# Clearing only the border cells of three padded image buffers

### Which function is being tuned?

```python
x = x + _L0_conv_ref(_ln_c(x), ...)
...
offset = jnp.clip(_conv(x, off_w, off_b), -max_off, max_off)   # 3x3, padding 1
mask = 2.0 * jax.nn.sigmoid(_conv(x, mask_w, mask_b))
y = _deform_conv(x, offset, mask, proj_w, proj_b)
```

### What was edited?

The three memsets over whole padded buffers become 18 memsets: for each buffer the first and the last row (both images, all three shifts), and for the left and the right shift one column each in each image. The interior cells are no longer cleared; the stage's copies write them.

```diff
             nc.gpsimd.memset(zero[:], 0.0).then_inc(s_const, 1)
             for pad in (pad_hi, pad_lo, pad_b):
-                last = nc.gpsimd.memset(pad[:], 0.0)
+                for y in (0, HP - 1):
+                    nc.gpsimd.memset(pad[:, :, :, y, :], 0.0)
+                for u in range(2):
+                    for kx, x in ((0, 0), (2, W - 1)):
+                        last = nc.gpsimd.memset(pad[:, u, kx, 1:1 + H, x:x + 1], 0.0)
             last.then_inc(s_const, 1)
```

### What did one profiled run look like?

How to read it: one execution, slowest core, us unless ns; L and a number is a source line. 1 busy time by engine, 2 the same in 40 slices (tenths; PEclk the granted TensorE clock), 3 DMA queues, 4 the chain that set the end, 5 groups by cost and what they waited for, 6 DMA issues and landing times. The chain is left out here.

```text
span 2795.1 us, 51959 instructions
## 1 busy us (share of the span) xinstructions
PE 2248.9 (80%) x16355; PEld 1636.7 (59%) x16356; DVE 1960.4 (70%) x4901; ACT 1350.5 (48%) x2920; POOL 1016.0 (36%) x922
## 2 busy tenths in 40 slices
PE   4727777777777605999999999997997697788898
PEld 3626666666666503667767767765666464455555
DVE  7879777787787695677677776765856576344576
ACT  2425555555555443566666666653332552444432
POOL 2057777777777464000000000004300476000376
PEclk9759888788888857999999999998877899899999
DMA  7778888888888536534445445432100464555343
GB/s 234 228 229 284 288 288 289 288 288 287 286 290 290 191 101 153 104 88 105 95 95 106 87 102 105 88 68 67 37 0 0 118 151 137 124 134 130 100 117 111
DMA packets 323643, 439.20 MB, mean 157 GB/s; under 512 B 137831, under 2 KB 246312, under 8 KB 323562
## 3 DMA queue, kind: packets, MB, share of 16 engines
q1 hardware_dynamic: 265194, 186.47, 27.9%
q0 software_dynamic: 58368, 251.71, 27.7%
HBM read 334.32 MB, written 75.83 MB: 147 GB/s over the span
## 5 line engine op out<-in xcount | busy, mean ns | idle before, releaser
L511 POOL DMA_INDIRECT dfm_gath<-corner_table,dfm_idx x387 | 410.4, 1060 | 257.5 <-SPq L461 139.8
L535 DVE SCALAR_TENSOR_TENSOR dfm_samp<-dfm_gath,dfm_wt,dfm_samp 128x192 f32<-128x192 f32 x1161 | 416.6, 415 | 93.3 <-ACT dfm_samp L562 84.2
L1218 DVE TENSOR_TENSOR ffn_hf<-ffn_hf,ffn_coef 128x512 f32<-128x512 f32 x384 | 267.9, 698 | 253.2 <-ACT ffn_hf L1134 229.8
L1054 PE MATMUL ffn_out<-w_dh,ffn_hh 128*128 128x192 f16 x1536 | 379.1, 247 | 20.6 <-DVE ffn_hl L1225 13.2
L1054 PE MATMUL ffn_out<-w_dh,ffn_hl 128*128 128x192 f16 x1536 | 378.8, 247 | 0.0
L1054 PE MATMUL ffn_out<-w_dl,ffn_hh 128*128 128x192 f16 x1536 | 378.8, 247 | 0.0
L644 PE MATMUL dfm_y<-dfm_wconv,dfm_sampT 128*128 128x192 f32 (+1 forms) x1204 | 281.8, 387 | 116.0 <-ACT dfm_sampT L573 116.0
L1134 ACT ACTIVATE ffn_hf<-ffn_up 128x512 f32<-128x512 f32 x384 | 229.1, 597 | 294.8 <-PE ffn_up L1042 292.2
L644 PEld LDWEIGHTS dfm_y<-dfm_wconv,dfm_sampT 128*128 128x128 f32 (+1 forms) x1204 | 238.3, 227 | 135.6 <-ACT dfm_sampT L573 125.3
L1961 POOL MEMSET w_ubl<- 64x4608 f16 x1 | 3.9, 3933 | 821.6 <-POOLq L84 821.6
L562 ACT ACTIVATE dfm_samp<-dfm_gath,dfm_wt 128x192 f32<-128x192 f32 x387 | 174.3, 455 | 260.8 <-DMA dfm_gath<-corner_table,dfm_idx 233.7
(11 more groups left out here) (435 smaller groups left out, 5623.4 us busy)
## 6 DMA issues: line engine op xcount, KB each, us to landing
ffn_coef<-comb_by_expert SPq DMA_DIRECT2D x256, 256.0 KB, 5.8
corner_table<-all_y SPq DMA_DIRECT2D x32, 768.0 KB, 6.9
slot_out<-moe_y SPq DMA_DIRECT2D x39, 384.0 KB, 2.9
all_x<-in_x SPq DMA_DIRECT2D x16, 768.0 KB, 9.2
dfm_gath<-corner_table,dfm_idx POOLq DMA_INDIRECT x387, 4.5
token_rows<-ffn_row SPq DMA_DIRECT2D x16, 384.0 KB, 2.8
token_rows<-moe_ring SPq DMA_DIRECT2D x16, 384.0 KB, 2.8
out<-all_x SPq DMA_DIRECT2D x16, 384.0 KB, 2.8
```

Source lines behind the costliest of these rows:

```text
L511: nc.gpsimd.indirect_dma_start(out=gath[t % BUF][:, n, :], out_offset=None, in_=table, in_offset=bass.IndirectOffsetOnAxis(ap=idx[:, t, n: ...
L535: last = nc.vector.scalar_tensor_tensor(out=s, in0=gath[u][:, n, c * C:(c + 1) * C], scalar=wt[:, u, n, c:c + 1], in1=s, op0=ALU.mult, op1 ...
L1054: last = nc.tensor.matmul(ps_o[j // 2][:, (j % 2) * C:(j % 2 + 1) * C], a[:, s, tok], b[:, n, :], start=(n == 0 and m == 0 and j % 2 == 0) ...
L1218: v.tensor_tensor(hf[:, n % HB], hf[:, n % HB], coef[:, load_of[n], :], ALU.mult).then_inc(s_hf, 1)
```

### How fast was the old version?

| what | value |
|---|---|
| median of three runs | 2802.4 us (2786.94 to 2806.14) |
| profiled execution, its time | 2797.01 us |
| its span | 2795.1 us |
| PE busy | 2248.9 us (80%) |
| DVE busy | 1960.4 us (70%) |
| ACT busy | 1350.5 us (48%) |
| POOL busy | 1016.0 us (36%) |
| mean granted TensorE clock | 0.881 of full speed |

### Did it help?

About level: a run takes 0.47% less time than it did.

The changed kernel takes 2797.85 us (median of 20 runs, 2776.61 to 2811.46), the kernel before 2812.2 us (median of 20 runs, 2786.94 to 2830.91, the three runs of the table above among them). The ratio is 0.9953 with a 95% interval of 0.9931 to 0.9976: faster by 0.24 to 0.69%, or 6.7 to 19.4 us of 2812.2. The ratios in this document leave out executions in a slower state of the chip, and they are not quotients of the medians.

The account below looks back on a forecast made before the run. The prediction took the first 20 us to be bounded by two tiny VectorE instructions locked out by GpSimd's clearing, a stall of about 9.2 us. It subtracted 9 from 2802.4 us to get 2793 us, range 2780 to 2805 us.

Parts of the forecast that it names:

- What bounded the start: First 20 us: two tiny VectorE tensor_scalar instructions, locked out while GpSimd clears, take 9.40 us; removing the stall saves about 9.2 us.
- ScalarE's wait: First stage: ScalarE's copies, which wait for the clearing, come later than the VectorE stall and do not hold the start.
- The cost of the 18 memsets: GpSimd's border clearing at the start: 0.20 us each, 3.6 us in all, ending near 6.3 us, before VectorE's first instruction.
- What takes over behind the stall: Kernel start: last offset-weight load, issued at 5.31 us, lands near 11 us and holds VectorE; gain at least 8 us.
- the shift is kept behind the first stage: The chain up to the last offsets at 149.38 us, and the gathering after it, shift as a whole.
- The sum: Whole kernel: 2802.4 - 9 = 2793 us.
- The strongest way to a slower kernel: Shifted work meets a lower granted TensorE clock: 1% more on 2248.9 us of matmuls costs 22 us, giving about 2816 us.

### Why was the prediction right, and where it was off?

**What bounded the start: right.** I read two 128x8 tensor_scalar instructions of VectorE, of 9.40 us and with no wait shown, as VectorE locked out by GpSimd's clearing. That lock-out is the main cause of the measured gain: GpSimd's clearing of the three whole buffers held the start of the kernel for 9.2 us (9.40 in place of 0.17 us). With only the border cleared the first of the two takes that 0.17 us, and the second stage's first gather is issued 9.42 us earlier (149.56 against 158.98 us). When GpSimd in the changed kernel streamed over a scratch tile that nobody waits for, the same instruction took 9.08 us again, the gather came at 158.91 us and the time was 1.0003 of before (0.9975 to 1.0031). With two buffers cleared whole and the third at its border the instruction took 3.94 us and the gather came at 153.64 us.

The Trainium skill, page "SBUF — State Buffer", section "Who interferes with whom", says that tensor_scalar, copy and cast, when their operands meet certain conditions, can use a second pair of SBUF ports that GpSimd also uses, as an exclusive lock. The traces agree for tensor_scalar, which waited 9.40 us. In a kernel that kept the whole clearing but wrote the two instructions of image 0 as scalar_tensor_tensor on the same tiles, these took 0.17 us beside GpSimd's stream, and the cast of 128x243 values wasn't held up either (0.41 us).

**That ScalarE's wait was not what held the start: right.** Its first copy, at 23.00 us before, waited last for TensorE's turned tiles, and these for VectorE; GpSimd had ended at 19.15 us. After the change the copy comes at 13.99 us. The line before the change and the one after it:

```profile
23.00 0.28 ACT L320 ACTIVATE off_pad_hi<-off_t 128x128 f16<-128x128 f32 x1 [3.30 <-PE off_t L120]
```

```profile
13.99 0.28 ACT L324 ACTIVATE off_pad_hi<-off_t 128x128 f16<-128x128 f32 x1 [3.30 <-PE off_t L120]
```

**The cost of the 18 memsets: right in effect, over-estimated.** At 0.20 us each I put them at 3.6 us with an end near 6.3 us; they took 2.95 us, from 2.67 to 5.62 us, and ended ahead of VectorE's first instruction at 7.04 us.

**What takes over behind the stall: this step failed.** I let the last load of the offset weights, issued at 5.31 us, land near 11 us and hold VectorE there, and took that for the floor of the gain, 8 us. The 5 us from issue to landing were of the right size: the profile of the kernel before lists a median of 5.0 us for the two loads of 60.8 KB. But 5.31 us and 5 us make 10.3 us and not 11. After the change that load was issued at 5.45 us and, by the 5.1 us that the profile lists there, was due near 10.5 us (an estimate). The cast of the weights ran at 10.53 us, directly behind the statistics with the same gap of 0.14 us as before, so the weights held nothing up. The start of the stage gained the full 9.01 us (normalising at 12.51 in place of 21.52 us).

**That the shift is kept behind the first stage: right.** The lead was 9.01 us at the start, 9.42 us at the second stage's first gather and 10.14 us at the attention stage, 1900 us into the run. So it didn't shift quite as a whole; what added the 0.4 us within the first stage is not shown.

**The sum: the gain right, the time in part by luck.** I subtracted 9 us from a median of three runs, 2802.4 us; the 9 lies between the floor of 8 us and the stall of 9.2 us and was not worked out further. Over 20 runs the kernel before takes 2812.2 us, and 9 us less is 2803.2 us, close to the upper end of my range. My base was 9.8 us too low and the two medians differ by 14.35 us and not by 9; these two misses partly cancel, and that the forecast of 2793 us lies only 4.85 us from the measured 2797.85 us is luck. The measured ratio stands for 6.7 to 19.4 us, which holds both the 9 us forecast and the 9.42 us that the traces show; the point estimate, 13.2 us, is above both, and the runs can't tell whether anything beyond 9.42 us is real.

**The strongest way to a slower kernel** was a lower granted clock of TensorE. In the single profiled pair just that hid the gain: the attention stage ran at 0.75 in place of 0.79 and took 258.37 in place of 246.13 us. It can't be shown to be an effect of the change: in two executions of other kernels that kept the long first stage the clock there was 0.82 and 0.76, and over whole executions the median of the clock was 0.877 in 20 runs of the changed kernel against 0.878 in 17 of the kernel before.

### What carries over to other kernels?

A tiny instruction with a duration of microseconds and no releaser can be a wait that the profile counts as work, as the 9.40 us here were: compare the same line's duration elsewhere, and look at which engine's instruction ends at the same moment. A clearing on GpSimd is not free because nobody waits for it early; shrink it. Giving the held instruction another form only moved the stall to the next tensor_scalar here, and the first gather came 3.62 us earlier in place of 9.42 us. Judge a gain of 0.3% by a mark ahead of the noisy stages and by many runs, not by the spans of one pair.

### What did the runs show of the hardware?

The lock-out is not given back between GpSimd instructions that follow one another closely: with all cells cleared in 18 memsets of 1088 cells per partition, which start about 0.95 us apart, VectorE's tensor_scalar waited 9.83 us, to the end of the last. Yet with two buffers cleared whole and the third by six memsets of 192 and 32 cells, which ran from 13.62 to 14.72 us, its wait ended at 13.91 us, just behind the first of the six (13.87 us). So it was let in between small memsets and not between those of 1088 cells; what decides it was not tried.

A VectorE instruction that is locked out holds up those behind it on its own queue: in the kernel before, the casts of the weights, which need no result of the stalled instructions, started only at 19.54 us. With the stalled instructions in the other form they ran beside the stream at 10.55 us.
